# The products of a quad of edge tiles by two VectorE instructions in place of one

### Which function is being tuned?

```python
npj = relu(layer_norm(node_feats @ Wp + bp, gp, betap))                     # (6250, 20)
kron = einsum('ea,ek->eak', npj[src], npj[dst]).reshape(E, -1)              # (200000, 400)
kron = relu(layer_norm(kron @ Wk + bk, gk, betak))                          # (200000, 256)
kron_feat = segment_sum(kron, dst)
logits = relu(concatenate([node_feats[dst], node_feats[src]], 1) @ We + be)
a = softmax of logits over the edges of one dst
context = relu(segment_sum((node_feats @ Wn + bn)[src] * a, dst))
# then a GRU cell, a linear map, layer norms
```

### Which lines change?

The instruction that makes the products of a quad (four tiles, 128 x 504 elements) is replaced by two over two tiles each (128 x 252 elements), issued back to back. The three waits ahead of it stay ahead of the first; the semaphore is raised once, by the second.

```diff
                 past(dve, e_t, n - 1)
-                tt(prods[:, s % 2, :].rearrange("p (j n a) -> p j n a", j=G, n=BN),
-                   feat[:, u, s * G:(s + 1) * G, PS0:PS0 + KA].unsqueeze(2).broadcast_to([P, G, BN, KA]),
-                   oh[:, u, s * P:(s + 1) * P].rearrange("p (j y) -> p j y", j=G)[:, :, s * BN:(s + 1) * BN]
-                   .unsqueeze(3).broadcast_to([P, G, BN, KA]), ALU.mult).then_inc(e_a, 1)
+                out = prods[:, s % 2, :].rearrange("p (j n a) -> p j n a", j=G, n=BN)
+                own_oh = oh[:, u, s * P:(s + 1) * P].rearrange("p (j y) -> p j y", j=G)[:, :, s * BN:(s + 1) * BN]
+                for lo in range(0, G, G // 2):
+                    ins = tt(out[:, lo:lo + G // 2],
+                             feat[:, u, s * G + lo:s * G + lo + G // 2, PS0:PS0 + KA].unsqueeze(2)
+                             .broadcast_to([P, G // 2, BN, KA]),
+                             own_oh[:, lo:lo + G // 2].unsqueeze(3).broadcast_to([P, G // 2, BN, KA]), ALU.mult)
+                ins.then_inc(e_a, 1)
```

### What did one profiled run look like?

One profiled execution on the slowest core, in us unless ns is written; L12 is line 12 of the kernel. 1 busy time (PEld: TensorE's weight loads), 2 busy tenths in 40 slices (PEclk: granted clock), 3 DMA queues, 4 the chain that ended last, 5 costly groups with the idle time before them and its releaser, 6 DMA issues. The chain is left out here.

```text
span 8347.5 us, 164677 instructions
## 1 busy us (share of the span) xinstructions
PE 5974.4 (72%) x30417; PEld 3865.5 (46%) x30418; DVE 5236.4 (63%) x17814; ACT 3918.2 (47%) x11530; POOL 5392.5 (65%) x4486
## 2 busy tenths in 40 slices
PE   5056666666666666667767878787878888787998
PEld 4044444444444444433334555454545555454444
DVE  8454444444444444445557777777777777776777
ACT  4022222222222222223357777777777777775333
POOL 0078888888888888732257777777777777775000
PEclk9566666666666666666679999999999999998888
DMA  3367777777777777767778888888888888886100
GB/s 140 61 105 103 103 103 103 103 104 103 104 104 103 103 104 103 97 214 278 277 226 223 226 225 228 223 227 225 228 221 228 225 228 225 223 227 186 33 19 18
DMA packets 1305738, 1331.36 MB, mean 159 GB/s; under 512 B 395583, under 2 KB 1175205, under 8 KB 1290425
## 3 DMA queue, kind: packets, MB, share of 16 engines
q0 software_dynamic: 370640, 628.26, 40.8%
q1 hardware_dynamic: 929504, 671.42, 29.5%
q10 hardware_dynamic: 5124, 27.73, 0.8%
HBM read 885.57 MB, written 441.17 MB: 159 GB/s over the span
## 5 line engine op out<-in xcount | busy, mean ns | idle before, releaser
L872 POOL DMA_INDIRECT arena_n<-tab_dram,idxs x2624 | 2572.5, 980 | 855.4 <-issue 759.1
L816 POOL DMA_INDIRECT lane_dram<-arena_e,idxq x1616 | 2611.4, 1616 | 523.9 <-issue 434.7
L1977 PE MATMUL ps<-arena_n 126*128 126x257 f32 x5234 | 1621.3, 415 | 434.4 <-DVE arena_e L1578 417.1
L1876 PE MATMUL ps<-arena_n,arena_r 128*128 x3232 | 1356.7, 592 | 354.8 <-ACT arena_r L956 354.8
L1977 PEld LDWEIGHTS ps<-arena_n 126*128 126x128 f32 x5234 | 883.7, 197 | 841.7 <-DVE arena_e L1578 533.2
L1876 PEld LDWEIGHTS ps<-arena_n,arena_r 128*128 128x128 f32 x3232 | 922.4, 299 | 642.6 <-issue 452.8
L1870 PE MATMUL ps<-oh 128*128 128x128 f32 x3232 | 656.2, 366 | 747.6 <-DVE oh L1386 724.5
L1041 ACT ACTIVATE junk<-arena_e 128x256 f32<-128x256 f32 x2616 | 1068.0, 412 | 253.7 <-DVE arena_e L1578 249.6
L1642 DVE SCALAR_TENSOR_TENSOR arena_e<-arena_e,rstd,ps 128x256 f32<-128x256 f32 x2608 | 1075.3, 474 | 31.6 <-DVE rstd L1648 30.9
L960 ACT ACTIVATE arena_e<-ps 128x256 f32<-128x256 f32 x1616 | 619.0, 383 | 1006.2 <-PE ps L1876 978.5
L1870 PEld LDWEIGHTS ps<-oh 128*128 128x128 f32 x3232 | 560.2, 261 | 986.8 <-DVE oh L1386 956.4
(11 more groups left out here) (316 smaller groups left out, 7709.6 us busy)
## 6 DMA issues: line engine op xcount, KB each, us to landing
arena_n<-m_dram SPq DMA_DIRECT2D x2624, 126.5 KB
arena_e<-src_dram SPq DMA_DIRECT2D x1616, 64.0 KB
m_dram<-arena_e SPq DMA_DIRECT2D x49, 1413.5 KB, 4.8
m_dram<-arena_e SPq DMA_DIRECT2D x49, 1285.0 KB, 4.5
arena_n<-tab_dram,idxs POOLq DMA_INDIRECT x2624
hist_dram<-arena_r SPq DMA_DIRECT2D x163, 253.0 KB
arena_n<-rec_dram SPq DMA_DIRECT2D x1616, 2.0 KB
lane_dram<-arena_e,idxq POOLq DMA_INDIRECT x1616
```

What stands on the lines that cost most here:

```text
L816: nc.gpsimd.indirect_dma_start(out=lane_dram, in_=msgs[:, u, j, :], in_offset=None, out_offset=bass.IndirectOffsetOnAxis(ap=idxq[:, u, j:j ...
L872: nc.gpsimd.indirect_dma_start(out=feat[:, u, i, :], out_offset=None, in_=tab_dram, in_offset=bass.IndirectOffsetOnAxis(ap=idxs[:, u, i:i ...
L1876: mm(ps[:, 2 + j, 0:D], oh_t[:, q, j * P:(j + 1) * P], at(x_all, nt[u * G + j], D, MSG), start=True, stop=True).then_inc(m_x, 1)
L1977: mm(ps[:, bank_of(i), 0:HC], prods_t[0:KM, s % 2, j * P:(j + 1) * P], m_ring[0:KM, i, :], start=True, stop=True).then_inc(e_h, 1)
```

### How fast was the old version?

| what | value |
|---|---|
| median of 3 runs | 8335.14 us (8326.51 to 8335.65) |
| the profiled execution's own time, its span | 8349.02 us, 8347.5 us |
| PE busy | 5974.4 us (72%) |
| PE weight loads busy | 3865.5 us (46%) |
| DVE busy | 5236.4 us (63%) |
| ACT busy | 3918.2 us (47%) |
| POOL busy | 5392.5 us (65%) |
| the products, line 1567, on DVE | 656 instructions, 446.7 us |

### What happened to the run time?

The kernel needs nearly the same time, 0.48% less.

The kernel with the split products took 8291.06 us (median of 5 runs, 8290.32 to 8299.33) beside 8334.16 us (median of 5, 8326.51 to 8335.65): a ratio of 0.9952, with a 95% interval of 0.9938 to 0.9967. It is 43 us faster. The profiled execution took 8290.88 us, its span is 8289.4 us. The profiled execution of before lay 15 us above its median, so the two traces differ by more than the medians do, by 58 us.

What follows compares the result with a forecast made beforehand. GpSimd's row gathers were taken to bound the edge loop; VectorE's extra 105 us would fit into its waits, leaving only a slightly longer drain: 8335 + 2 us, so 8337 us, range 8320 to 8361.

Steps and rivals of the forecast that it cites:

- GpSimd's gathers pace the loop: Edge loop, 5500 to 6000 us: GpSimd busy 381.3 us with 390 gathers; gaps of some 0.29 us nearly all the rest.
- The cost of two halves: VectorE's products in the edge loop: 420 ns a half, 840 ns both; 0.16 us more per quad, 105 us in all.
- VectorE has room for the extra in its waits: VectorE, 4200 to 7400 us: some 96 us extra fits into 154.4 us of waits for rows and 76.4 us unassigned.
- So the gathers keep their pace: Edge loop: GpSimd seldom waits for products of two groups earlier before reusing a slot, 6.4 us, so gathers are not slowed.
- The drain some tenths longer: Drain left at the end: some tenths of a microsecond longer, in a forecast of 8335 + 2 us.

### Why was the prediction wrong?

Forecast were 8337 us and no difference; measured were 8291 us, 0.5% less, and the cause lies in a term that the sum did not have.

- **GpSimd's gathers pace the loop: right.** The idle time around the 2624 gathers was 855.4 us before and 854.9 us after, and the loop became shorter by 49.5 us, which is the 49.2 us by which the gathers became shorter.
- **The cost of two halves: a half was sized right, the pair too large.** 420 ns a half was estimated and 416 ns measured. But the second half begins 0.33 us after the first, so that the pair took 0.75 us and not 0.84. The extra was 0.07 us per quad and not 0.16: the products' busy time rose from 446.7 to 491.3 us, by 45 us where 105 were forecast. This did not decide the outcome.
- **VectorE has room for the extra in its waits: right.** Its waits for gathered rows fell from 154.4 to 34.6 us between 4200 and 7400 us, by more than the extra, while its waits for TensorE ahead of its copies rose from 65.3 to 168.8 us. GpSimd never waited longer than its usual 0.3 us gap for the products.
- **"So the gathers keep their pace": this step failed.** The gather was taken as a fixed 0.98 us, and VectorE's action on GpSimd was looked for in semaphore waits alone, where it was 6.4 us. But 0.98 was a mean of a usual 949 ns and of some long gathers. A product reads two inputs from SBUF; a gather that begins within about half a microsecond after a product's start waits until the product ends. In the kernel before, 327 gathers of 2624 were lengthened in this way, by 82.4 us; with the halves 147, by 32.6 us.
- **The drain some tenths longer: not seen.** From the last gather's start to the end of the span it was 730.9 us before and 726.6 us after.

The main cause of the measured gain is that VectorE's products held up GpSimd's gathers by 32.6 us in all instead of 82.4. That the products' second input in SBUF is what holds the gathers, and that the time falls when they are not held, was shown from three sides. With unsplit products that have one input in SBUF (a copy with the multiplication left out, 672 ns long) the gathers fell from 980 to 948 ns and the time to 0.9945 (0.9928 to 0.9962) of before: the gain, without the split. With unsplit products and a small instruction ahead of each, which lengthens VectorE's program as much as the split does, the gathers stayed at 979 ns and the time at 1.0006 (0.9997 to 1.0016): the delay alone gives nothing. With the one-hot read from PSUM, so that one input of the product is left in SBUF, the gathers were 949 ns unsplit and 946 ns split, and the two kernels were within 7 us of each other; both were slower than before (1.006 and 1.0047), because TensorE then had to wait for the products ahead of two turns, and these waits alone cost 1.0051.

Why the split shortens the hold was not tried by itself, and only part of it can be put down to the halves as such. The two run back to back and act much like one product of 0.75 us with a gap: of the 147 lengthened gathers 118 were held to the end of the second half, 29 to the end of the first, and 61 slipped through the gap without a delay. An estimate from the traces gives each gather the mean lengthening of the gathers that began as long after a product in the kernels with whole products. With whole products at the starts that the first halves had, the lengthening would have been some 50 us instead of 32.6; with pairs of halves at the starts that the whole products had before, some 64 us instead of 82.4. So about 20 of the 50 us come from the shorter hold, and about 30 from products that began at other places against the gathers. That second part varies without any split: with TensorE's two waits alone added and whole products kept, the lengthening was 47.5 us, and with the small instruction ahead of each product 83.7 us (traces of different chips). Some of it may belong to the profiled execution of before, which lay 15 us above its median. Why the products fell at better places stays open; it was luck, as far as is known, and no gain to be counted on from a split.

The Trainium skill states the rule that was overlooked, in "SBUF — State Buffer", section "Who interferes with whom": a VectorE instruction with two SBUF inputs contends with a GpSimd instruction that reads SBUF. The Trainium skill adds in "SBUF — State Buffer", section "SBUF: two separate sides", that whichever of the two starts first gets the shared ports for the whole instruction, and the other is blocked. The trace agrees for the gathers: a gather reads its index list from SBUF, and one that was lengthened in the kernel before ended 0.82 us after the product's end. The trace does not show the reverse: no product took over 0.76 us, though hundreds began while a gather ran.

### What carries over to other kernels?

When an engine paces a loop, compare the mean of its instruction with the median: 980 against 949 ns over 2624 gathers was 82 us that belonged to another engine, and no semaphore wait showed it. Beside GpSimd's gathers, the length of each VectorE product with two SBUF inputs was a cost of its own. Two halves held the gathers less than one whole, but at the same places by only about 20 us of 50 (an estimate); moving the second input out of SBUF, or leaving it out, removed the hold. A remedy that needs a new wait can cost more than the contention that it removes: two waits of TensorE cost 0.5%, all that the split had gained.

### What did the runs show that was not expected?

A gather is open to the hold only at its start. In the kernel before, 55 products began in the first 0.1 us of a gather and one of these gathers was long; all 63 gathers that began 0.1 to 0.2 us after a product's start were. A product over the gather's later part did nothing. Once let go, a lengthened gather took 0.82 us more, nearly all of its usual 0.95.

Other VectorE instructions in the same trace fit this. The one that normalizes (line 1642), with one full-size input in SBUF and the other in PSUM, was running as 729 gathers began, and none of them was lengthened. The product of weights and one-hot on 96 columns (line 1589), with both inputs in SBUF, was running as 23 began, and 18 were lengthened.

The tensor_scalar operations beside the gathers looked guilty and were at most a small part. In the trace of before, those on the 126 columns of iota ran beside some 210 of the 356 lengthened gathers; with the product's second SBUF input gone they ran as often, and the gathers stayed at 948 ns. Here the gather seems to hold up VectorE: the two took 405 and 352 ns on average over the loop of before, and about 0.34 and 0.28 us where they began in the first 0.4 us of a gather. That direction was read from the trace and not tried by itself.
